# Gated layer: setup taken into the stage before it, another order of its first part, the swap of halves as products, and earlier weight loads

**Profiler page.** How to read it: one execution, slowest core, us unless ns; L and a number is a source line. 1 busy time by engine, 2 the same in 40 slices (tenths; PEclk the granted TensorE clock), 3 DMA queues, 4 the chain that set the end, 5 groups by cost and what they waited for, 6 DMA issues and landing times. The chain is left out here.

```text
span 1188.6 us, 21067 instructions
## 1 busy us (share of the span) xinstructions
PE 953.2 (80%) x7840; PEld 699.2 (59%) x7840; DVE 639.0 (54%) x1202; ACT 447.9 (38%) x791; POOL 185.4 (16%) x265
## 2 busy tenths in 40 slices
PE   1039749882999997699999488889899764999997
PEld 1039746651444444499999345555555443999996
DVE  6976435666999995334433254444444345433331
ACT  1026414335888883133333123333333330333331
POOL 1500000000000000122222312222222101222221
PEclk9569969895999999699999799999999986999999
DMA  1000060000111015511111460000000037011110
GB/s 45 0 1 1 0 227 1 0 0 5 37 36 71 35 71 206 239 37 36 33 30 25 140 288 1 1 1 0 0 0 0 2 154 294 28 32 34 37 34 3
DMA packets 18976, 64.89 MB, mean 55 GB/s; under 512 B 6141, under 2 KB 10495, under 8 KB 13920
## 3 DMA queue, kind: packets, MB, share of 16 engines
q1 hardware_dynamic: 14112, 49.31, 11.0%
q0 software_dynamic: 4512, 10.46, 3.1%
q10 hardware_dynamic: 288, 4.26, 0.8%
HBM read 55.39 MB, written 10.45 MB: 55 GB/s over the span
## 5 line engine op out<-in xcount | busy, mean ns | idle before, releaser
L984 PE MATMUL gatec_s_ps<-gatec_e,gatec_diag 64*64 64x512 f32 x1024 | 119.1, 604 | 22.2 <-DVE gatec_diag L896 22.2
L947 ACT ACTIVATE gatec_e<-gatec_e 128x2048 f32<-128x2048 f32 x64 | 120.1, 1908 | 23.9 <-DVE gatec_e L888 23.4
L1427 ACT ACTIVATE moe1c_hid<-moe1c_h_ps,moe1c_wa 128x128 f32<-128x128 f32 x192 | 54.8, 368 | 141.3 <-PE moe1c_h_ps L1518 141.3
L1427 ACT ACTIVATE moe0c_hid<-moe0c_h_ps,moe0c_wa 128x128 f32<-128x128 f32 x184 | 52.5, 368 | 131.1 <-PE moe0c_h_ps L1518 131.1
L454 PE MATMUL s4b_prod<-s4b_vd,s4b_cw 128*64 128x64 f32 x1024 | 60.6, 226 | 50.2 <-DVE s4b_cw L419 50.2
L1518 PEld LDWEIGHTS moe1c_h_ps<-moe1c_xt,moe1c_wa 128*128 128x128 f32 x768 | 91.0, 195 | 2.8 <-issue 1.6
L1518 PE MATMUL moe1c_h_ps<-moe1c_xt,moe1c_wa 128*128 128x128 f32 x768 | 91.4, 278 | 1.2 <-DVE moe1c_xt L1372 1.2
L454 PEld LDWEIGHTS s4b_prod<-s4b_vd,s4b_cw 128*64 128x64 f32 x1024 | 60.4, 141 | 50.5 <-ACT s4b_vd L430 50.5
L1763 DVE TENSOR_REDUCE attn_qk<-attn_s_ps 128x4 f32<-128x512 f32 x64 | 58.4, 955 | 58.8 <-PE attn_s_ps L1947 58.8
L1518 PEld LDWEIGHTS moe0c_h_ps<-moe0c_xt,moe0c_wa 128*128 128x128 f32 x736 | 87.3, 195 | 2.7 <-issue 1.6
L1518 PE MATMUL moe0c_h_ps<-moe0c_xt,moe0c_wa 128*128 128x128 f32 x736 | 87.7, 278 | 1.2 <-DVE moe0c_xt L1372 1.2
(11 more groups left out here) (433 smaller groups left out, 1608.0 us busy)
## 6 DMA issues: line engine op xcount, KB each, us to landing
tower_w_all<-f_w SPq DMA_DIRECT2D x9, 1028.0 KB, 16.8
moe_w_all<-f_w SPq DMA_DIRECT2D x9, 1024.0 KB, 22.7
moe_w_all<-f_w SPq DMA_DIRECT2D x8, 1028.0 KB, 13.1
room<-f_w SPq DMA_DIRECT2D x8, 1024.0 KB, 4.8
rows<-tower_h ACTq DMA_DIRECT2D x2, 2080.0 KB, 12.6
gate_ab<-a_neg SPq DMA_DIRECT2D x1, 4096.0 KB, 12.3
tower_h<-h_mid SPq DMA_DIRECT2D x1, 1536.0 KB, 10.6
moe_b_all<-f_b SPq DMA_DIRECT2D x1, 1152.0 KB, 6.9
```

Source lines behind the costliest of these rows:

```text
L947: nc.scalar.activation(part, part, ACT.Exp).then_inc(e_ready, 1)
L984: last = mm(s_ps[par][to, r, cols], lhs[of], rhs[of, cols], start=start, stop=stop)
L1427: nc.scalar.activation(hid[:, par, m], h_ps[par][:, m], gelu, bias=wa[:, par, DC * FF + m:DC * FF + m + 1]).then_inc(hid_ready, 1)
```

**Old kernel.**

| what | value |
|---|---|
| median of three runs | 1186.83 us (1186.06 to 1189.88) |
| the profiled execution, its own time | 1190.7 us |
| its span in the profile | 1188.6 us |
| busy over the span | PE 953.2, PEld 699.2, DVE 639.0, ACT 447.9, POOL 185.4 us |
| mean granted TensorE clock | 0.918 |

**Task.**

```python
h = s4_kernel_of(x)                       # K = 2 Re(einsum(C*B, exp(log_dA * l))), 8 x 256 x 256
h = h + gated(layernorm(h))               # below
h = h + switch_moe(layernorm(h))          # top-1 of 8 experts, 256 -> 1024 -> 256, gelu
h = h + rope_attention(layernorm(h))      # 16 heads of 16, causal
h = h + capacity_moe(layernorm(h))        # top-2 with capacity 256, and a fallback expert

def gated(x):
    xc, z = split(x @ W_in)               # 256 -> 512 + 512
    xc = silu(causal_conv(xc, width=4))   # depthwise
    xc = layernorm(xc) * gamma + beta
    xp = xc @ W_xproj                     # 512 -> 1 + 16 + 16
    delta = clip(softplus(xp[..., :1]), 1e-6, 10)
    A = -clip(softplus(A_param), 0.1, 10)
    decay = clip(exp(delta[..., None] * A), 1e-6, 1)     # 512 x 16 for each token
    y = xc * einsum('bsn,bsin->bsi', Bm * Cm, decay) + xc * D
    return (y * silu(z)) @ W_out
```

**Patch.** The change has seven parts. (1) The gated layer's small loads, its A and its column sums are made in the s4a block, on GpSimd, ScalarE and TensorE. (2) The block ln0 goes: gatea makes the statistics of the first four tiles, starts, and makes those of the other twelve after VectorE's first back. (3) Sixteen unread products stand at gatea's head. (4) In gatea, VectorE runs its front three sequences ahead, and TensorE's transposes back of sequence b go into front(b+2), between the transposes of the input and the x products. (5) The block gateb goes into gatec; the column that delta needs is made first, and the halves are swapped by products with the identity. (6) The first expert layer's w1 is loaded at the end of gatec; the second one's w2 is loaded for four of nine experts during attention, whose own weights are issued by ScalarE and whose first statistics cover two tiles in place of four. (7) The unread products ahead of the expert products are ten in place of fourteen, and no longer wait for the rows to be stored.

```diff
+def three_ahead(eng, items, front, back, late, then):
+    def three(t, par, turn, more=True):
+        back(t + 1, 1 - par, turn + par)
+        if more:
+            front(t + 3, 1 - par, turn + 1 + par)
+        late(t, par, turn)
+    front(0, 0, 0)
+    front(1, 1, 0)
+    back(0, 0, 0)
+    then()
+    front(2, 0, 1)
+    with eng.Fori(0, (items - 3) // 2) as i:
+        three(2 * i, 0, i)
+        three(2 * i + 1, 1, i)
...
@@ s4a @@
+    (scalar)  Exp and Ln of t1, gwx[:, m] = wx[:, m] * gb[:, 0, m] x4, c1c0 <- r_ps, ahead of c_re, c_im
+    (gpsimd)  t1, gbs, top, ap_: eight small operations, ahead of its three doublings
...
+                    pe.wait_ge(gate_small, 80)
+                    pe.wait_ge(gb_spread, 2)
+                    for k in range(2):
+                        for m in range(IC):
+                            last = nc.tensor.matmul(r_ps[:, k, 0:XP], gbs[:, k, m], wx[:, m], start=m == 0, stop=m == IC - 1)
+                    last.then_inc(sums_made, 1)
                     pe.wait_ge(da_ready, 2)
...
@@ gatea, vector @@
-                    dve.wait_ge(a_steps, 3)
-                    dve.wait_ge(small_loaded, 80)
...
-                    dve.wait_ge(sums_made, 1)
-                    v.tensor_copy(c1c0[:], r_ps[:, :, 0:XP]).then_inc(wx_made, 1)
+                    variance(0)
+                    scale(0)
...
+                    def rest():
+                        variance(1)
+                        scale(1)
+                    three_ahead(dve, NB, front, back, late, rest)
-                    pipelined3(dve, NB, front, back, late)
@@ gatea, tensor @@
-                    pe.wait_ge(small_loaded, 80)
...
-                    pe.wait_ge(wx_made, IC + 1)
+                    for _ in range(16):
+                        mm(z_ps[:, 0], ident_h[:], spread(ident_h[:], 1, 4), start=True, stop=True, skip_group_check=True)
                     pe.wait_ge(w1_sem, 16)
...
                         last.then_inc(x_turned, 1)
+                        if not first_two(b):
+                            y_turn(b - 2, par)
                         pe.wait_ge(xt_ready, upto(b))
...
+                        if type(b) is int and b == NB - 1:
+                            y_turn(NB - 2, 0)
                         pe.wait_ge(act_ready, upto(b))
...
@@ gateb @@
-                    sp.wait_ge(own_half, 2)
-                    for k in range(2):
-                        to, of = slice(k * H, (k + 1) * H), slice((1 - k) * H, (2 - k) * H)
-                        sp.dma_start(bc[to, 1]..., bc[of, 0]...).then_inc(swapped, 16)
-                        sp.dma_start(delta[to, 1], delta[of, 0]).then_inc(swapped, 16)
-                    sp.wait_ge(swapped, 64)
@@ gatec @@
+                    sp.wait_ge(arg_ready, upto(NT - 1, NCH))
+                    for e_no in range(NE // 2):
+                        sp.dma_start(next_w1_all[:, e_no], next_w1[e_no]).then_inc(next_w1_loaded, 16)
+                    sp.wait_ge(e_ready, upto(NT - 1, NCH))
+                    sp.wait_ge(sum_done, upto(NT - 2))
+                    for e_no in range(NE // 2, NE):
+                        sp.dma_start(next_w1_all[:, e_no], next_w1[e_no]).then_inc(next_w1_loaded, 16)
...
+                    facts(slice(0, 1))
+                    v.tensor_scalar(sp1, xp[:, :, 0], -1.0, None, op0=ALU.mult).then_inc(chain, one())
+                    settled()
+                    v.tensor_tensor(sp1, sp1, xp[:, :, 0], ALU.min).then_inc(soft, 1)
+                    facts(slice(1, XP))
...
+                    args(0, 0, 0)
+                    dve.wait_ge(halves_turned, 2)
+                    v.tensor_copy(delta[:, 1], swap_ps[:, NT * NA:NT * NA + NT]).then_inc(halves_ready, 1)
+                    v.tensor_copy(bc[:, 1].rearrange("p t n -> p (t n)"), swap_ps[:, 0:NT * NA]).then_inc(halves_ready, 1)
...
+                        for k in range(2):
+                            last = mm(swap_ps[k * H:(k + 1) * H, cols], ident[:, (1 - k) * H:(2 - k) * H], of, start=True, stop=True)
@@ experts, tensor @@
-                pe.wait_ge(rows_stored, 16)
                 pe.wait_ge(ids_ready, 1)
-                for _ in range(14):
+                for _ in range(10):
@@ attention @@
-        PARTS = (slice(0, 4), slice(4, NT))
+        PARTS = (slice(0, TPB), slice(TPB, NT))
...
+                for e in range(LATER):
+                    sp.dma_start(next_w2_all[:, e].rearrange("p m d -> p (m d)"), next_w2[e]).then_inc(next_w2_loaded, 16)
```

More of the change, by code:

```diff
@@ L42 @@
 EARLY = 7
+LATER = 4
+WIDE = DC * FF + FC
 LN2_HI = 0.693359375
@@ L103, in pipelined, with pipelined3 @@
     back(last, last % 2, last // 2)
-def pipelined3(eng, items, front, back, late, late_first=False):
+def pipelined3(eng, items, front, back, late, late_first=False, then=lambda: None):
     def three(t, par, turn, more=True):
@@ L126, in pipelined3 @@
     three(items - 2, items % 2, (items - 2) // 2, more=False)
+    late(items - 1, (items - 1) % 2, (items - 1) // 2)
+def three_ahead(eng, items, front, back, late, then):
[7 more added lines that the diff above has]
+    back(0, 0, 0)
+    then()
+    front(2, 0, 1)
+    with eng.Fori(0, (items - 3) // 2) as i:
+        three(2 * i, 0, i)
+        three(2 * i + 1, 1, i)
+    for t in range(2 * ((items - 3) // 2), items - 1):
+        three(t, t % 2, t // 2, more=t + 3 < items)
     late(items - 1, (items - 1) % 2, (items - 1) // 2)
@@ L233, in s4_kernel @@
             squared = sem("squared")
+            ap_, wx, gwx, taps, gb, c1c0, gate_small, gate_loaded, a_stored = gate_early
+            t1 = sb("t1", [P, DI * NA // P])
+            top = sb("top", [P, DI * NA // P])
+            gbs = sb("gbs", [P, 2, IC, P])
+            r_ps = ps("r_ps", [P, 2, 64])
+            a_steps, a_made, gb_spread, sums_made = (sem(n) for n in ("a_steps", "a_made", "gb_spread", "sums_made"))
             def double(eng, e, made, one, total, a, b, re, im_, m, k):
@@ L510, in stats_finish, with gated_layer @@
     dve.wait_ge(made, total())
[L513 to L538, removed]
+def gated_layer(nc, h, ident, ident_h, w_in, gamma, beta, d_param, w_out, a_neg, room, y, gate_early, big, next_w1, next_w1_all,
+                next_w1_loaded, next_w2, next_w2_all, next_w2_loaded):
     H = P // 2
@@ L550, in gated_layer @@
         bc = sb("bc", [P, 2, NT, NA])
+        both = sb("both", [P, 2, DI])
+        raw = both[:].rearrange("p k i -> p (k i)")[:, 0:NT * XP].rearrange("p (t x) -> p t x", x=XP)
+        ap_, wx, gwx, taps, gb, c1c0, gate_small, gate_loaded, a_stored = gate_early
         inner = stats_tables(nc, ctx, "gate_in")
         in_six, (_, _, _, _, in_mean, in_rstd), _, _ = inner
[L553 to L560, removed]
+        rows_loaded, a_loaded, raw_moved = sem("rows_loaded"), sem("a_loaded"), sem("raw_moved")
         with ExitStack() as ctx2:
@@ L599, in gated_layer, with first_two @@
             stats_done = sem("stats_done")
+            def first_two(b):
+                return type(b) is int and b < 2
             with nc.Block() as block:
@@ L665, in late @@
                             nc.scalar.copy(tile_of(xc, TPB * b + k), y_ps[:, k]).then_inc(y_moved, 1)
-                    pipelined3(act, NB, front, back, late)
+                    pipelined3(act, NB, front, back, nothing, then=lambda: root(1))
+                    y_out(NB - 2)
+                    y_out(NB - 1)
                 @block.vector
@@ L682, in _, with settled, variance @@
-                    for m in range(IC):
-                        v.tensor_scalar(gwx[:, m], wx[:, m], gb[:, 0, m:m + 1], None, op0=ALU.mult).then_inc(wx_made, 1)
-                    dve.wait_ge(sums_made, 1)
-                    v.tensor_copy(c1c0[:], r_ps[:, :, 0:XP]).then_inc(wx_made, 1)
-                    dve.wait_ge(wx_made, IC + 1)
-                    dve.wait_ge(ones_made, 3)
+                    def settled():
+                        dve.wait_ge(chain, total())
+                    def variance(n):
+                        s = PARTS[n]
+                        for t in range(s.start, s.stop):
+                            v.bn_stats(rows_six[:, t], h[:, t]).then_inc(chain, one())
+                        settled()
+                        v.tensor_tensor(r_sum[:, s], rows_six[:, s, 1], rows_six[:, s, 4], ALU.add).then_inc(chain, one())
+                        v.tensor_tensor(r_diff[:, s], rows_six[:, s, 1], rows_six[:, s, 4], ALU.subtract).then_inc(chain, one())
+                        v.tensor_tensor(r_var[:, s], rows_six[:, s, 2], rows_six[:, s, 5], ALU.add).then_inc(chain, one())
+                        settled()
+                        v.tensor_scalar(mean[:, s], r_sum[:, s], 0.5, None, op0=ALU.mult).then_inc(chain, one())
+                        v.tensor_scalar(r_var[:, s], r_var[:, s], 1.0 / DM, EPS, op0=ALU.mult, op1=ALU.add).then_inc(chain, one())
+                        v.scalar_tensor_tensor(r_diff[:, s], r_diff[:, s], 0.25, r_diff[:, s], op0=ALU.mult,
```

(69 more changed lines are left out.)

200 lines of the change are left out of this document (91 added, 109 removed).

**Predicted.** Where the change acts, TensorE was taken to stand idle or wait, while gatec and the expert loops are full of products. Gains of 12 + 9 + 5 + 8 + 5 + 2 - 1 = 40 us gave 1147 us, range 1136 to 1159.

**After the run.** The edit saved 1.7% of the run time.

| | before | after |
|---|---|---|
| median | 1187.76 us (4 runs) | 1167.21 us (4 runs, 1165.48 to 1171.80) |
| ratio | | 0.9829, 95% interval 0.9801 to 0.9857 |
| span of the profiled execution | 1188.6 us | 1167.0 us |
| busy PE, DVE, ACT, POOL | 953.2, 639.0, 447.9, 185.4 us | 957.6, 642.9, 457.0, 189.4 us |

The account below looks back on a forecast made before the run.

Parts of the forecast that it names:

- the term for the head of attention: Start of attention: a gain of about 1 us, as for the head of the second expert layer.
- The head of gatea: Start of gatea: x products about 14 us earlier, some 2 given back for twelve tiles' statistics; term 12 us.
- The loop and its end: gatea: waits for xn and xt go, 1.57 times six, 9 us; last wait of 3.58 and half-clock products go, 5.
- Between gatea and gatec: TensorE's wait of 22.18 us there falls to 14, as block change, DMA swap and most wide facts go: 8 us.
- The first expert layer: Its start: weights that start some 7 us earlier bring xn forward by 5 us.
- The setup in the first stage: Setup of s4a: hides behind VectorE, with perhaps 1 us lost to contention.
- gatec was to stay as it is: gatec, like the expert loops, is full of products and stays unchanged; no gain counted.
- The head of the second expert layer: Start of that layer: a gain of about 1 us.
- The way that was named for the other side: Half of gatea and part of gatec at 1.2 GHz eat all 40 us and 5 more: 1192; slower given 0.02.

**Why the prediction was wrong, and where it was right.**

The forecast was 1147 us with a range of 1136 to 1159; measured were 1167.21 us.

The step that failed is the term for the head of attention, put at a gain of about 1 us. The change moved attention's own three loads (w_qkv, w_o and the rope table) from SyncE, where they stood first, to ScalarE's queue, where they run beside SyncE's loads of the rows and of 9 MB of w1. The prediction counted that part of the change as nothing. In the profile the rope table, 32 KB, took 20.4 us to land in place of 4.5, TensorE's wait at the head of attention grew from 13.82 to 30.90 us, and the kernel's lead over the one before fell there from 38.6 to 23.8 us. This is the main cause of the outcome, and it is shown: with the three loads alone put back on SyncE, ahead of its others, the kernel took 1153.4 us, inside the range, and the wait was 13.82 us again; with the three loads alone moved in the kernel before, it took 1213.26 us against 1187.16. Most of it is the traffic beside them: with the loads left on ScalarE's queue and w1 held until they had landed, the table took 8.1 us and the kernel 1159.87 us, and from the end of the expert layer to attention's first transposes it was 22.0 us, against 34.3 with the whole change and 17.4 with the loads on SyncE. The 4.6 us that remain there go with ScalarE's queue: it issued the table 2.5 us later than SyncE did, and the rows still ran beside it. The 4 MB of early w2 are not the cause: without them the table took 22.5 us. The Trainium skill, page DMA: Bandwidth & Descriptors, section on queues, rings and completion order, says that each DMA engine takes turns between the queues that have work, one packet at a time; the trace agrees in so far as both queues moved data at once, 1.08 MB on the small loads' queue beside 10.49 MB, and no run here shows the turns themselves.

With the loads back on SyncE the kernel won 33.8 us of the 40 by its times, and 38.4 by the two profiles. The 6.2 and 1.6 us that are then missing are too near the spread between executions to be put down to one term.

The other terms, one by one:

- The head of gatea was put at 12 us by the third sequence: 14 at the first x products, less 2 for the statistics that were moved behind the first convolution. Counted from the last block (lead -1.5) it won 16.4 us up to the first x products and 18.1 up to the second, as the first ran in 3.72 us in place of 5.45. It then gave back 4.4: TensorE waited 3.34 us for the statistics, and the transposes behind that wait ran at 1.2 GHz. That leaves 13.7. Near in size, but the price of the late statistics was missed by half and the faster first products were not in the sum; that the sixteen unread products ahead of them are the reason is not shown, as no run took them away.
- The loop and its end were put at 9 and 5 us; they won 8.1 (from the third to the eighth x products 55.0 us in place of 63.1) and 5.8. Right in size, but not because both waits went in each sequence. In every second one TensorE still waits 1.33 us for xt, because ScalarE loads an activation table before the copy. The kernel before has no such loads inside the loop, and the second square root stands ahead of the loop now. That it causes them was shown with the old order (VectorE two sequences ahead, the transposes back behind the `raw` products): there TensorE waited 2.20 us behind each, and the kernel took 1187.49 us; one silu on a spare column ahead of the loop took the loads out of it and brought 1178.65 us. With the new order it was not tried. Two sequences take 22.2 us, where the forecast of 10.5 each makes 21. That the sum still came out is partly luck: in the profile before, one sequence took 14.9 us, its x products running at 1.2 GHz in part (6.00 us in place of 3.72), and that one was gone too; without these 2.3 us the loop won 5.8 of the 9.
- Between gatea and gatec 14 us were to be left of 22.18; 15.0 were, a gain of 7.1 for 8. Near. The forecast spoke of three table loads that stay there; the traces have four before (from 272.43, 278.31, 279.84 and 286.03) and four after.
- The first expert layer was to win 5 us. It won 7.4 (28.5 us from gatec to its first products in place of 36.0). The term was too small: not only w1 landed earlier, also the store of the rows, with little of that traffic beside it, took 6.8 us in place of 13.2, and the gathers behind it 2.7 in place of 5.9. No run parted the earlier w1 from the fewer unread products.
- The setup in the first stage was to cost 1 us and cost 1.5 up to the last transposes of s4b (0.5 to 1.5 in the profiles with this setup). Right.
- gatec was to stay as it is. It took 167.1 us in place of 165.6, with its first 64 products in 9.95 us in place of 9.19.
- The head of the second expert layer was to win 1 us. From attention's end to its first expert products it is 38.3 us, and 38.0 before: nothing. The gather of the rows lands earlier (3.1 against 4.3 us), but the layer's first 5.4 us of products ran at a granted clock of 0.50 (its first transposes took 1.94 us in place of 1.07), and its routing came 3.1 us later for it.
- With the three loads on SyncE the head of attention would still not have won its 1 us: the first transposes came 2.2 us earlier, and 2.97 us of waiting behind fourteen tiles' statistics in one piece, with products of 3.53 us in place of 1.98 behind that wait, took it back.

The way that was named for the other side, a clock at 1.2 GHz for long stretches, did not come: in gatea the granted clock was 0.98 after and 0.94 before. The means of the whole kernel, 0.946 and 0.918, say less, as the kernel before alone spreads from 0.915 to 0.944.

**What to carry to other kernels.**

When a change moves a load to another queue, ask what runs beside it from then on and which engine waits for it; a load of 32 KB that stood first in its queue can land more than 15 us later when it runs beside megabytes that nobody needs yet. Issue what is waited for first and on the same queue as the bulk, or hold the bulk until it has landed. Look for a function with another activation table right ahead of a loop: the loads that it caused here stood inside the loop, and one activation of the loop's own function, put between, took them out.

**What the runs showed of the hardware.**

A small load beside bulk traffic: the rope table of 32 KB took 4.5 to 5.0 us where it was issued ahead of everything, 8.1 us on ScalarE's queue beside the rows of `h` and without w1, and 20.4 to 25.2 us beside the rows and w1.

ScalarE's table loads took 1.28 us each in every profile, and the operation behind one began 1.30 us after the load began (193.92 and 195.22, 200.87 and 202.17). The Trainium skill, page ScalarE: Activation LUTs, section on what ACT_TABLE_LOAD costs, states about 1283 ns for the load, with which the trace agrees, and about 2.66 us for a switch with the drain; here TensorE's wait in the same place of the loop was 2.20 us with the load and 0.92 without it, 1.28 us more, and the measurement decides.

The same products at two clocks: sixteen x products took 3.72 us where the granted clock was 1.00 (the level of 2.4 GHz) and 5.13 to 6.61 us where it was in part at 1.2 GHz (0.68 over the 5.40 us ones, 0.55 over the 6.61). With the old order they took 5.40 us behind both of the loop's later waits of 2.20 us, and mostly 3.72, though 5.13, 5.40 and 6.00 once each, behind waits of 0.80 to 0.92. That the longer wait is the reason is not shown: the third x products, behind equal waits, took 3.72 and 3.71 us in two profiles of the changed gatea and 6.33 and 6.54 in two others. So of the 8.4 us that the table loads cost with the old order, three times 1.28 are waits for xt, and 3.2 are x products that were slower, in part perhaps by chance.
